# Low parts of the keys: from VectorE and PSUM to GpSimd and SBUF, with a second ScalarE writing, in a decoder's merged program

### What is the reference?

```python
k = heads(key, Wk, bk, Sk)                 # key = value = context, 16 heads of 16
v = heads(value, Wv, bv, Sk)
q_prime = relu(einsum('bhnd,fd->bhnf', q, Wqf))
k_prime = relu(einsum('bhnd,fd->bhnf', k, Wkf)) * attention_mask[:, None, :, None]
kv = einsum('bhnf,bhne->bhfe', k_prime, v)
out = einsum('bhmf,bhfe->bhme', q_prime, kv) / (q_prime . sum_n(k_prime) + 1e-08)
return out @ Wo.T + bo
```

### Which lines change?

ScalarE writes each half group of keys twice from PSUM: rounded into `kh`, and in float32 into `kf`, which lies in the no longer needed weight buffer `w32`. The second writing frees the PSUM bank. GpSimd subtracts `kh` from `kf` in SBUF; VectorE's subtraction goes. SyncE's queue stacks high and low rows alike; GpSimd's queue and its small ordering operation (`tick`) go.

```diff
+        kf = w32[:, 0:2 * GN].rearrange("p (c n) -> p c n", c=2)
 # SyncE
-            def high_keys(i, g):
+            def stack_keys(i, g):
                 sp.wait_ge(kt_hi, (i * NG + g + 1) * 2)
                 for pair in range(4):
                     rows = slice(pair * PC, (pair + 1) * PC)
                     for n in range(2):
                         sp.dma_start(kk[n * PC:(n + 1) * PC, g, pair, :, :], kh[rows, g, :, :]).then_inc(kk_ready[g], 16)
+                sp.wait_ge(kl_made, (i * NG + g + 1) * 2)
+                for pair in range(4):
+                    rows = slice(pair * PC, (pair + 1) * PC)
+                    sp.dma_start(kk[2 * PC:3 * PC, g, pair, :, :], kl[rows, g, :, :]).then_inc(kl_ready[g], 16)
...
             for i in range(B):
                 for g in range(NG):
                     sp.wait_ge(c_ready, i * NG + g + 1)
                     if i + 1 < B:
                         load(i + 1, g)
                     keep(i, g)
-                high_keys(i, 2)
+                stack_keys(i, 2)
                 if i + 1 < B:
-                    high_keys(i + 1, 0)
-                    high_keys(i + 1, 1)
+                    stack_keys(i + 1, 0)
+                    stack_keys(i + 1, 1)
 # GpSimd
-            def low_keys(i, g):
-                pool.wait_ge(kt_ready, (i * NG + g + 1) * 2 + 2)
-                pool.wait_ge(ticked, i * NG + g + 1)
-                pool.tensor_tensor(tick[:, :], env.ones[:, 0:1], env.ones[:, 0:1], ALU.mult).then_inc(ticked, 1)
-                for pair in range(4):
-                    rows = slice(pair * PC, (pair + 1) * PC)
-                    pool.dma_start(kk[2 * PC:3 * PC, g, pair, :, :], kl[rows, g, :, :]).then_inc(kl_ready[g], 16)
+            def low_keys(i, g, c):
+                pool.wait_ge(kt_ready, (i * NG + g) * 2 + c + 1 + 2)
+                pool.tensor_tensor(kl[:, g, c, :], kf[:, c, :], kh[:, g, c, :], ALU.subtract).then_inc(kl_made, 1)
...
+                if made(i, t):
+                    low_keys(*made(i, t))
                 if t % GT == GT - 1:
                     g = t // GT
                     if i + 1 < B:
                         split(i + 1, g)
-                    if g == 0:
-                        low_keys(i, 2)
-                    elif i + 1 < B:
-                        low_keys(i + 1, g - 1)
 # ScalarE, keys(i, g, c)
                 act.activation(kh[:, g, c, :], ps[:, K_BANK[c], 0:GN], ACT.Identity,
                                bias=env.col("bk0", c)).then_inc(kt_hi, 1)
+                if i or g:
+                    act.wait_ge(kl_made, (i * NG + g - 1) * 2 + c + 1)
+                act.activation(kf[:, c, :], ps[:, K_BANK[c], 0:GN], ACT.Identity,
+                               bias=env.col("bk0", c)).then_inc(kt_ready, 1)
 # VectorE
-            def keys(i, g, c):
-                v.wait_ge(kt_hi, (i * NG + g) * 2 + c + 1)
-                v.scalar_tensor_tensor(kl[:, g, c, :], ps[:, K_BANK[c], 0:GN], env.col("bk0", c), kh[:, g, c, :],
-                                       ALU.add, ALU.subtract).then_inc(kt_ready, 1)
...
-                if made(i, t):
-                    keys(*made(i, t))
```

More of the change, by code:

```diff
@@ L247, in linear_layers @@
         fl = sb("fl", [TT, 2, 2, 512], BF16)
-        tick = sb("tick", [P, 1], F32)
         kv1 = sb("kv1", [P, 2, 4, 33], F32)
@@ L281, in linear_layers @@
         kept = [sem(f"kept{g}") for g in range(NG)]
-        ticked = sem("ticked")
+        kl_made = sem("kl_made")
         wf_hi, wf_ready = sem("wf_hi"), sem("wf_ready")
@@ L379, in high_keys @@
                         sp.dma_start(kk[n * PC:(n + 1) * PC, g, pair, :, :], kh[rows, g, :, :]).then_inc(kk_ready[g], 16)
-            high_keys(0, 0)
-            high_keys(0, 1)
+                sp.wait_ge(kl_made, (i * NG + g + 1) * 2)
+                for pair in range(4):
+                    rows = slice(pair * PC, (pair + 1) * PC)
+                    sp.dma_start(kk[2 * PC:3 * PC, g, pair, :, :], kl[rows, g, :, :]).then_inc(kl_ready[g], 16)
+            stack_keys(0, 0)
+            stack_keys(0, 1)
             for i in range(B):
@@ L413, in split @@
                                    ALU.subtract).then_inc(c_ready, 1)
-            def low_keys(i, g):
-                pool.wait_ge(kt_ready, (i * NG + g + 1) * 2 + 2)
-                pool.wait_ge(ticked, i * NG + g + 1)
-                pool.tensor_tensor(tick[:, :], env.ones[:, 0:1], env.ones[:, 0:1],
-                                   ALU.mult).then_inc(ticked, 1)
-                for pair in range(4):
-                    rows = slice(pair * PC, (pair + 1) * PC)
-                    pool.dma_start(kk[2 * PC:3 * PC, g, pair, :, :], kl[rows, g, :, :]).then_inc(kl_ready[g], 16)
+            def low_keys(i, g, c):
+                pool.wait_ge(kt_ready, (i * NG + g) * 2 + c + 1 + 2)
+                pool.tensor_tensor(kl[:, g, c, :], kf[:, c, :], kh[:, g, c, :], ALU.subtract).then_inc(kl_made, 1)
             def power(n, lo, hi, count):
@@ L428, in power @@
                                    ALU.pow).then_inc(n.rstd_ready, 1)
-            pool.sem_inc(ticked, 1)
             pool.wait_ge(w_own, 1)
@@ L439, in _ @@
             pool.memset(up[:, :, :], 0.0).then_inc(pads_zero, 1)
-            low_keys(0, 0)
-            low_keys(0, 1)
+            for g in range(2):
+                for c in range(2):
+                    low_keys(0, g, c)
             for s in range(SLOTS):
@@ L917, in _ @@
             v.wait_ge(bd_zero, 1)
-            for g in range(2):
-                for c in range(2):
-                    keys(0, g, c)
             for s in range(SLOTS):
```

### What did one profiled run look like?

How to read it: one execution, slowest core, us unless ns; L and a number is a source line. 1 busy time by engine, 2 the same in 40 slices (tenths; PEclk the granted TensorE clock), 3 DMA queues, 4 the chain that set the end, 5 groups by cost and what they waited for, 6 DMA issues and landing times. The chain is left out here.

```text
span 2317.8 us, 58001 instructions
## 1 busy us (share of the span) xinstructions
PE 2111.6 (91%) x24253; PEld 1662.6 (72%) x24318; DVE 1572.7 (68%) x3093; ACT 1184.7 (51%) x2119; POOL 1562.6 (67%) x1366
## 2 busy tenths in 40 slices
PE   5888888999869668899999999999999999987997
PEld 3666667777745356688888888888888888854454
DVE  4799988777745695566666666667666676654334
ACT  4767776767611326555555555555555555521111
POOL 5334334332226346799999999999999999972664
PEclk9999999999979688899999999999999999998999
DMA  6454554545332100000000000000000000001531
GB/s 176 123 165 121 169 169 123 156 126 144 98 119 76 55 1 28 34 29 29 28 2 28 28 29 28 28 24 6 29 29 28 28 28 2 29 10 61 152 117 37
DMA packets 91466, 156.15 MB, mean 67 GB/s; under 512 B 14673, under 2 KB 70702, under 8 KB 91206
## 3 DMA queue, kind: packets, MB, share of 16 engines
q1 hardware_dynamic: 85062, 140.14, 19.7%
q0 software_dynamic: 6144, 12.30, 2.1%
HBM read 89.94 MB, written 25.58 MB: 50 GB/s over the span
## 5 line engine op out<-in xcount | busy, mean ns | idle before, releaser
L2295 DVE SCALAR_TENSOR_TENSOR gc_s<-ps,gc_rk,gc_mask 128x224 f32<-128x224 f32 x768 | 304.8, 446 | 227.7 <-PE ps L2117 224.0
L412 POOL TENSOR_TENSOR ll_cl<-ll_c,ll_ch 128x1000 bf16<-128x1000 f32 x48 | 107.8, 2247 | 351.8 <-ACT ll_ch L664 351.8
L2038 POOL TENSOR_TENSOR gc_pl<-gc_s 128x896 bf16<-128x896 f32 x192 | 321.8, 1690 | 7.6 <-ACT gc_s L2241 7.5
L2230 ACT ACTIVATE x_chan<-ps,cols 128x512 f32<-128x512 f32 (+1 forms) x192 | 130.0, 677 | 346.1 <-PE ps L2083 345.8
L2134 PE MATMUL ps<-gc_vf,gc_s 128*112 128x129 bf16 x1536 | 285.2, 224 | 0.5 <-POOL gc_pl L2038 0.5
L2095 PE MATMUL ps<-shared_w,shared_raw 128*128 128x128 bf16 x4608 | 283.5, 218 | 0.0
L2134 PE MATMUL ps<-gc_vf,gc_pl 128*112 128x129 bf16 x1536 | 282.8, 221 | 0.0
L2134 PE MATMUL ps<-gc_vl,gc_s 128*112 128x128 bf16 x1536 | 282.3, 219 | 0.0
L2095 PEld LDWEIGHTS ps<-shared_w,shared_raw 128*128 128x128 bf16 x4608 | 270.6, 96 | 13.4 <-ACT gc_kf L2231 0.4
L2083 PE MATMUL ps<-shared_raw,shared_w 128*128 128x512 bf16 (+1 forms) x1088 | 262.6, 377 | 8.8 <-POOL gc_vf L2022 5.5
L2241 ACT ACTIVATE gc_s<-gc_s 128x896 f32<-128x896 f32 x192 | 182.9, 953 | 146.2 <-DVE gc_s L2329 143.2
(11 more groups left out here) (271 smaller groups left out, 5487.3 us busy)
## 6 DMA issues: line engine op xcount, KB each, us to landing
ll_c<-in_ctx_t SPq DMA_DIRECT2D x48, 500.0 KB, 6.3
ll_kk<-ll_kh SPq DMA_DIRECT2D x384, 62.5 KB, 2.3
shared_raw<-ctx_split SPq DMA_DIRECT2D x32, 750.0 KB, 5.2
ll_kk<-ll_kl POOLq DMA_DIRECT2D x192, 62.5 KB, 2.3
ctx_split<-ll_ch SPq DMA_DIRECT2D x48, 250.0 KB, 5.0
ctx_split<-ll_cl SPq DMA_DIRECT2D x48, 250.0 KB, 5.6
e_wtb<-e_rows SPq DMA_DIRECT2D x16, 448.0 KB, 5.4
e_w<-in_w1b SPq DMA_DIRECT2D x8, 736.0 KB, 4.9
```

The lines of the kernel that those rows point to most:

```text
L2038: pool.tensor_tensor(pl[:, h, lo:hi, :], s[:, h, lo:hi, :], high_of(h, lo, hi, 0, QN), ALU.subtract).then_inc(p_ready, 1)
L2295: m = v.scalar_tensor_tensor(s[:, k % 2, t, :].rearrange("p (a q) -> p a q", q=S), ps[:, SC_BANK[j % 2], o:o + QN].rearrange("p (a q) -> p ...
```

### How long did it take before?

| | |
|---|---|
| median of 3 runs | 2322.01 us (2321.57 to 2323.15) |
| profiled execution, its own time | 2319.6 us |
| its span | 2317.8 us |
| busy share PE / PEld / DVE / ACT / POOL | 91 / 72 / 68 / 51 / 67 % |
| context writings on ScalarE (`ll_ch<-ll_c`, L664) | x48, median 1027 ns, the last at 603.3 us |
| DMA `ll_kk<-ll_kh`, SyncE's queue | x384, 62.5 KB each, 2.3 us from issue to landing |
| DMA `ll_kk<-ll_kl`, GpSimd's queue | x192, 62.5 KB each, 2.3 us |
| DMA `ctx_split<-ll_ch` / `ctx_split<-ll_cl`, SyncE's queue | x48 each, 250 KB, 5.0 / 5.6 us |

### What was expected?

A loop of slots through TensorE, ScalarE and VectorE was taken as the bound, VectorE fullest from 200 to 400 us, TensorE from 400 to 600. Terms -20 + 10 + 7 + 15 + 2 = +14 gave 2336 us, between 2298 and 2372.

### Did it help?

Run time went up by 0.84%.

| | before | after |
|---|---|---|
| median | 2322.58 us (4 runs, 2321.57 to 2324.53) | 2342.44 us (4 runs, 2337.98 to 2345.51) |
| ratio, 95% interval | | 1.0084 (1.0071 to 1.0097) |
| profiled execution / span | 2319.6 / 2317.8 us | 2338.0 / 2336.2 us |

The kernel became 20 us slower. VectorE is relieved: in the windows of the kernel after it falls from 180.87 to 154.07 us of the 200. ScalarE rises, and TensorE does less in the same time.

The account below looks back on a forecast made before the run.

Parts of the forecast that it names:

- VectorE's relief: Before 400 us, about half of 96 subtractions of 737 ns leave VectorE: up to 37 us back, 20 us credited.
- The second writing: On ScalarE: 24 slots after 400 us lose 0.4 us each, 10 us; delayed token weights cost 7 us.
- SyncE's queue: At a batch's end, four more issues, 2.8 us, delay load and context copies; charged 1 us x 15 batches.
- The start: At the kernel's start, keys wait for GpSimd's long preamble, costing perhaps 2 us.
- The stated way to a faster kernel: VectorE alone sets slots before 400 us, ScalarE's additions fit its idle time: 37 us back, 2285 us; faster 0.27.

### Why the time came within the forecast range, and which terms of the sum were wrong

The kernel went from 2322.58 to 2342.44 us, +20 us. The main cause is ScalarE's second writing of the keys, which GpSimd's subtraction follows. With VectorE's subtractions simply left out and the low rows still on GpSimd's queue the kernel took 2302.55 us, so VectorE's relief gave 20.6 us. With the second writing and GpSimd's subtraction added to that it took 2342.88 us, 40 us more. SyncE's longer queue would have cost 24 us by itself and cost nothing beside the second writing. The four combinations, all without VectorE's subtractions, measured

| | low rows on GpSimd's queue | on SyncE's queue |
|---|---|---|
| no second writing | 2302.55 | 2326.9 |
| second writing | 2342.88 | 2342.44 |

The kernel at 2302.55 us also lacks GpSimd's subtractions, and no run took them out by themselves. Two things say that they cost little. The old kernel with the longer queue alone took 2347.14 us; less the relief of 20.6 us that is 2326.5 us, and with the subtractions 2326.9 us were measured. And in the traces of the two kernels with the second writing neither TensorE nor VectorE nor ScalarE waited for a subtraction, or for the rows stacked from it, between 60 and 780 us. At the start they count: there ScalarE's second writing waited 3.6 us for one in the changed kernel, behind GpSimd's work at the start.

The prediction said 2336 us, between 2298 and 2372, as -20 for VectorE, +17 for the second writing, +15 for SyncE's queue, +2 at the start. Direction and range held, but the sum came near by luck: the relief was put too high and the queue was charged in full, and the two errors nearly cancel.

- VectorE's relief: up to 37 us were expected before 400 us, where VectorE was the fullest engine (180.87 of 200 us), and 20 us of it were credited as what the second writing would leave. This step failed most. Left alone, the relief had given 10.0 us by the slot that begins at 399.85 us in the kernel before, and 17.1 us by the stage's last slot. At the first of these slots the changed kernel was not ahead but 14.5 us behind, and it lost only 6.0 us more up to the last one. That 20.6 us came out for the whole kernel, beside a credit of 20 us that was meant for something else, is chance.
- The second writing: with the 17 us taken off the relief for it, the sum held 34 us for it, and with GpSimd's subtraction it cost 40 us on the relieved kernel (29 us when an operation of about that size was added to the old kernel). The places were right, the split was not: 27.5 of the 40.7 us by which the traces with and without it differ at the last slot had been lost by the slot near 400 us. It was priced as 0.4 to 0.5 us where ScalarE's own idle time ran out. In a batch's first four slots it acts twice: it delays the features of the first slot (in the batch looked at TensorE's wait grew from 0.54 to 1.11 us), and in the second it stands ahead of the token weights (from 1.91 to 2.48 us). In the other two thirds of a batch the changed kernel is 14 us behind the relieved one over the stage (195.4 + 193.3 against 189.3 + 185.4 us), nearly all that the relief gained there; that this is the delay ahead of the context writing and the next slot's values was not tested. The count was wrong too: after 400 us there are 16 context writings, not 24, and 62 of the 96 subtractions lie before.
- TensorE's clock had no term in the sum. In the batch looked at it was 0.57 of full speed over 3.35 us behind the longer wait, where before it held 1.00. Compared with the old kernel plus one ScalarE operation, where the same thirds of batches 4 to 7 took 14.06 us at full clock, the changed kernel's 14.79 to 14.95 us at 0.88 to 0.89 put the clock at some 0.8 us each time, some 6 us for the seven batches in which it fell (an estimate across two kernels). The longer wait alone does not bring it down: in these batches of the old kernel plus one operation TensorE waited 2.51 us at the same place.
- SyncE's queue: 15 us were added to the sum. The mechanism is real: four more issues of 2.49 us delay the load and the copies, and with the queue alone changed ScalarE's context writing waited 17.7 us in 12 batches and the kernel lost 24 us. In the changed kernel that wait was 2.0 us, because ScalarE, behind its second writings, comes to the context writing later, when the copies have landed. Counted from a batch's first writing of the values by VectorE and averaged over batches 5 to 14, the last copy of the first group lands at 10.1 us and the writing over that group starts at 11.7 us in the kernel before; 13.1 and 13.4 us with the queue alone; 12.7 and 13.2 us in the changed kernel. Two delays that end in the same slot were added where only the longer counts. With the second writing left out the wait was 19.3 us again; with the token weights moved ahead of it, it rose to 6.3 us, and of the 20 us hoped for only 6 came back.
- The start, 2 us forecast: the first slot began 2.8 us later, and the reason given, keys that wait for GpSimd at the start, is in the trace (the 3.6 us above).
- The stated way to a faster kernel, 2285 us, asked for 37 us from VectorE; the relief alone gave 20.6 us.

The Trainium skill, "TensorE: Matmul & The Clock Gate", section "HAM oscillation — how this bites in real kernels", describes a kernel in which a wait ahead of each block of products drops TensorE to half clock again each time. This trace agrees in part: behind the 2.48 us wait the 128x256 products took 0.42 instead of 0.27 us, but the clock fell in seven of 15 batches, and it held behind waits of 2.51 us in the old kernel plus one ScalarE operation.

The Trainium skill, "DMA: Bandwidth & Descriptors", section "Issuing engines are not separate DMA queues", says that issuing from several engines saves only the sequencer's time, usually little beside the transfer. The first half agrees, the low rows land as fast from either queue (2.3 us before, 2.0 us after). The second does not hold here: one issue takes 0.62 us (four in 2.49 us) against 2.0 us to landing, and the four put alone on SyncE's queue cost 24 us.

What stays open: why the clock fell in some batches and held in others behind the same waits, and how the 40 us divide between the two waits, the clock and the delays of the other slots.

### What carries over to other kernels?

Two delays that end at the same point of a loop don't add: before summing them, see which resource each arrives at, and charge the later one. The sign of that shows in experiments, too: here taking one away returned nothing (the queue) or less than its price (the second writing, 15.5 us) while the other was there, so the pair has to be measured as a square of four kernels, not one at a time. And moving work off the fullest engine did not pay here, because the engine that took it over stands ahead of it in the same loop: ScalarE feeds VectorE in every slot, and 0.67 us on it cost more (40 us) than 0.74 us taken from VectorE gave (20.6 us).

### What was not expected of the hardware?

TensorE's clock did not follow the length of the wait. In the changed kernel seven of the first thirds of batches 1 to 15 show a mean clock under 0.95, against two before, with the same products in them and, in batch 7, a wait of 2.48 us in place of 1.91 us. But with an operation of 701 ns added to ScalarE in the old kernel the waits were as long, and in batches 3 to 8 the clock stayed at 1.00; and with VectorE's subtractions left out, where the waits at this place were at most 1.94 us, it fell in four batches. And issuing, not moving, was the price of small transfers: eight issues of 62.5 KB on SyncE's queue took 4.9 to 5.6 us, while each landed about 2 us after its issue.
